# Expert weights requested in six 512-column transfers per expert in place of two

**Profile.** One profiled execution on the slowest core, in us unless ns is written; L12 is line 12 of the kernel. 1 busy time (PEld: TensorE's weight loads), 2 busy tenths in 40 slices (PEclk: granted clock), 3 DMA queues, 4 the chain that ended last, 5 costly groups with the idle time before them and its releaser, 6 DMA issues. The chain is left out here.

```text
span 1833.9 us, 29648 instructions
## 1 busy us (share of the span) xinstructions
PE 1567.0 (85%) x11040; PEld 1310.9 (71%) x11040; DVE 1099.8 (60%) x2361; ACT 647.1 (35%) x1056; POOL 623.5 (34%) x458
## 2 busy tenths in 40 slices
PE   3568998998998989989989874399999999999996
PEld 2256776776775866866767674399888888888885
DVE  3745366366464474573563534288777777777773
ACT  3233322332231232133133111255555555555452
POOL 2010013013122131130130130465666566657664
PEclk8679999999999999999999987699999999999998
DMA  9842353444334444533623564499999999999995
GB/s 366 306 185 93 120 205 99 152 169 156 124 142 160 154 150 136 182 131 122 219 93 120 190 235 167 123 272 274 255 264 259 264 252 256 257 263 260 260 266 85
DMA packets 89131, 356.97 MB, mean 195 GB/s; under 512 B 14208, under 2 KB 15632, under 8 KB 67856
## 3 DMA queue, kind: packets, MB, share of 16 engines
q1 hardware_dynamic: 56208, 287.62, 45.5%
q0 software_dynamic: 32768, 67.26, 16.6%
HBM read 294.28 MB, written 60.56 MB: 193 GB/s over the span
## 5 line engine op out<-in xcount | busy, mean ns | idle before, releaser
L545 POOL DMA_INDIRECT out<-e_y,table x128 | 239.0, 1867 | 214.2 <-issue 171.3
L339 PE MATMUL bank<-e_xt_hi,e_gu_hi 128*128 128x256 f32 x1024 | 296.2, 289 | 1.6 <-DVE e_xt_lo L1354 1.6
L341 PE MATMUL bank<-e_xt_hi,e_gu_lo 128*128 128x256 f32 x1024 | 291.6, 285 | 0.0
L340 PE MATMUL bank<-e_xt_lo,e_gu_hi 128*128 128x256 f32 x1024 | 291.5, 285 | 0.0
L484 POOL TENSOR_TENSOR rstd<-var_e,const 128x2 f32<-128x2 f32 (+1 forms) x40 | 66.1, 1658 | 636.4 <-DVE row_max L1213 374.4
L339 PE MATMUL bank<-normed_hi,cring 128*128 128x256 f32 x704 | 209.0, 297 | 26.4 <-DMA cring<-cw_split 13.9
L340 PE MATMUL bank<-normed_lo,cring 128*128 128x256 f32 x704 | 201.5, 286 | 0.0
L341 PE MATMUL bank<-normed_hi,cring 128*128 128x256 f32 x704 | 201.5, 286 | 0.0
L339 PEld LDWEIGHTS bank<-e_xt_hi,e_gu_hi 128*128 128x128 f32 x1024 | 198.1, 193 | 1.8 <-issue 1.8
L340 PEld LDWEIGHTS bank<-e_xt_lo,e_gu_hi 128*128 128x128 f32 x1024 | 198.3, 194 | 0.0
L341 PEld LDWEIGHTS bank<-e_xt_hi,e_gu_lo 128*128 128x128 f32 x1024 | 198.1, 193 | 0.0
(11 more groups left out here) (190 smaller groups left out, 2988.3 us busy)
## 6 DMA issues: line engine op xcount, KB each, us to landing
cring<-cw_split SPq DMA_DIRECT2D x88, 1024.0 KB, 5.2
e_w<-in_ew SPq DMA_DIRECT2D x64, 1024.0 KB, 5.8
cring<-cw_split SPq DMA_DIRECT2D x88, 512.0 KB, 4.9
e_w<-in_ew SPq DMA_DIRECT2D x64, 512.0 KB, 6.0
cw_split<-cring SPq DMA_DIRECT2D x11, 1536.0 KB, 6.0
cw_raw<-in_cw SPq DMA_DIRECT2D x11, 768.0 KB, 7.9
out<-resid SPq DMA_DIRECT2D x9, 512.0 KB, 2.9
weights<-in_gw SPq DMA_DIRECT2D x1, 4128.0 KB, 20.1
```

Of the source, the lines that this page charges most:

```text
L339: eng.matmul(out_, w_hi, m_hi, start=start, stop=False)
L340: eng.matmul(out_, w_hi, m_lo, start=False, stop=False)
L341: return eng.matmul(out_, w_lo, m_hi, start=False, stop=stop)
L545: eng.indirect_dma_start(out, bass.IndirectOffsetOnAxis(ap=table[:, e * HALVES + h, 0:1].bitcast(u32), axis=0), e_y[e % 2][:, h, :], None, ...
```

**Old kernel.**

| what | us |
|---|---|
| time, median of 3 runs | 1844.93 (1840.59 to 1845.34) |
| profiled execution, its own time | 1835.67 |
| profiled execution, span | 1833.9 |
| TensorE matmul busy | 1567.0 (85%) |
| VectorE busy | 1099.8 (60%) |
| ScalarE busy | 647.1 (35%) |
| GpSimd busy | 623.5 (34%) |
| DMA, mean over the span | 195 GB/s |

**Computes.**

```
x2 = x.reshape(T, d)                                    # T = 2048 tokens, d = 512
probs = softmax(x2 @ gate_w.T);  top_w, top_i = top_k(probs, 8)
# each expert takes up to C = 256 of its tokens, in order of arrival
xg[e] = tokens of expert e                              # (64, 256, 512)
h = silu(einsum('ecd,edf->ecf', xg, w_gate)) * einsum('ecd,edf->ecf', xg, w_up)   # f = 256
y = einsum('ecf,efd->ecd', h, w_down)
out[token] += weight * y                                # for every chosen (token, expert)
```

**Change tried.** Each expert's gate and up weights (2048 columns) are requested in four transfers of 512 columns, and its down weights (1024 columns) in two; a row of a transfer is 2 KB in place of 8 and 4 KB. The semaphores that ScalarE waits on count four and two transfers instead of one each. Buffers, bytes and the points at which the requests may be issued are the same.

```diff
-        GU, DN = 2 * KD * FE, (FE // P) * D
+        GU, DN, PIECE = 2 * KD * FE, (FE // P) * D, D
...
             def load_up(e):
-                eng.dma_start(e_w[e % 2][:, 0:GU], ew[e][:, 0:GU]).then_inc(e_gu_in[e % 2], 16)
+                for at in range(0, GU, PIECE):
+                    eng.dma_start(e_w[e % 2][:, at:at + PIECE], ew[e][:, at:at + PIECE]).then_inc(e_gu_in[e % 2], 16)
 
             def load_down(e):
-                eng.dma_start(e_w[e % 2][:, GU:WE_N], ew[e][:, GU:WE_N]).then_inc(e_d_in[e % 2], 16)
+                for at in range(GU, WE_N, PIECE):
+                    eng.dma_start(e_w[e % 2][:, at:at + PIECE], ew[e][:, at:at + PIECE]).then_inc(e_d_in[e % 2], 16)
...
-                eng.wait_ge(e_gu_in[par], loads(e, 2))
+                eng.wait_ge(e_gu_in[par], loads(e, 2, GU // PIECE))
...
-                eng.wait_ge(e_d_in[par], loads(e, 2))
+                eng.wait_ge(e_d_in[par], loads(e, 2, DN // PIECE))
```

**Forecast.** It took GpSimd's wait for scatter-add landings to bound the expert stage, with TensorE and DMA near full. Of a 43 us gain, DMA room left about half: 22 off 1845 gives 1823 us, 8 in 10 between 1793 and 1852.

**Outcome.** The edit cost 0.56% of the run time.

The kernel became slower: 1849.91 us (median of 20 runs) against 1838.93 us (20 runs of the kernel before, timed beside it), ratio 1.0056, 95% interval 1.0039 to 1.0073. (The ratios of this document are estimated from all the runs timed side by side and differ a little from the quotients of the medians.) The forecast was 22 us faster.

What follows compares the result with a forecast made beforehand.

Steps and rivals of the forecast that it cites:

- What set the pace: Expert stage: GpSimd's scatter-adds wait for the last pair to land, 6.9 us by median; about 2.8 us waiting per expert.
- The 6.9 us that the forecast gave for the landing: Expert stage: median landing time the forecast took for the last pair, before which GpSimd may not start the next.
- The first step that failed: Expert stage DMA queues: if served packet by packet, 2 KB weight packets let scatter-adds land 1 to 3 us sooner.
- The second step that failed: Expert stage: a scatter packet waiting behind only 2 KB of weights was taken to mean landing 1 to 3 us sooner.
- The third: SyncE, expert stage: four more issues per expert on an idle engine, plus more completion packets; no time charged.
- more than an expert's time to spare: Expert stage weights: they land later, but with more than an expert's time to spare.
- The sum: Expert stage: early pace would shrink 480 us by some 9%, 43 us; DMA room allows about half, so 22 us.
- The strongest way to the slower side: Expert stage: 2 KB weight reads at 0.16 us each make 12.2 us per expert, not 10; about 1970 us; slower overall 0.19.

**Why the prediction was wrong.**

What set the pace was read rightly. GpSimd may not start an expert's two scatter-adds (a pair) until those of the expert before have landed, and in 57 of the 58 periods looked at it starts 0.84 to 1.0 us after their last completion. (The 6.9 us that the forecast gave for the landing is one transfer's; the pair took 9.15.) With that wait moved back by one expert (odd experts added into another tensor, their sum left out of the output) the kernel before fell from 1842.88 to 1782.57 us, and the changed one to 1785.42 us, both a ratio of 0.9685 to the kernel before.

The main cause of the loss is that the gate and up weights are now asked for by four requests one after the other, 1.4 us from the first to the last start. Their tail is served while the scatter-adds are, and the pair's last completion comes later: 9.37 us after its start in place of 9.15. GpSimd's period, from one pair's start to the next, is that time plus 0.9 us, 10.32 us in place of 10.09, and over 63 periods that is some 14 us; from its first scatter-add to its last the expert stage grew by 13.1 us in the trace. That the cost sits in this cut is shown: cutting these weights alone took 1.0068 of the time before, cutting only the down weights 1.0013 (0.9990 to 1.0036). That it works through lateness is supported, not proven: one uncut request, 1.12 us later, took 1.0068 too, and between 6 and 8 us after a pair's start the weights held 5.0 of 16 DMA engines in place of 2.2, and 4.8 to 5.7 in the other kernels that were slower (the gate and up weights cut alone, the same six transfers with rows of 8 and 4 KB, the one late request).

The first step that failed: smaller packets were to let the scatter-adds land 1 to 3 us sooner. With 2 KB packets but two transfers per expert the time was unchanged (1.0005) and so were the first and the last of the pair's 32 completions (6.09 and 9.15 us after its start, 6.23 and 9.15 before). In the changed kernel the first completion did come 0.8 us sooner, but by the cut and not by the packets: six transfers with rows of 8 and 4 KB did the same (5.32 us). So the size of a row did not decide when the scatter-adds got their turn. The Trainium skill ("DMA: Bandwidth & Descriptors", section "Queues, rings and completion order") says that an engine drains a run of typically 9 to 17 descriptors from one queue before it turns to the next; the unchanged completions with 2 KB rows agree with a grain coarser than a row, but no run here shows its length.

The second step that failed: that a scatter-add which is served sooner lands sooner was taken for granted. GpSimd waits for the last completion of the two transfers, not for the first. Service was moved forward at the pair's head and taken away at its end, and only the end counts.

The third: four more issues on an idle SyncE were priced at nothing. SyncE had time for them, but the requests are in series, 0.43 us each by median. With that serial time the tail of the weights came into the scatter-adds' stretch. The forecast looked only at whether the weights would come too late for their own reader and gave them more than an expert's time to spare. They had 9.9 us before and 8.4 after, a little less than an expert's 10, and were in time, and still did harm.

The sum also took a DMA share of 0.92 to 0.96 for a limit. With the odd experts added into another tensor the same engines moved 285 GB/s in place of 251 and TensorE ran full, at 9.21 us per expert. The room was larger than thought; the change did not reach it. The strongest way to the slower side, dear 2 KB reads, was not what happened: a 2 KB weight packet took 84 ns by median and an 8 KB one 309, so four small ones cost 27 ns more. In the kernel with the 1.12 us delay the engines were idler than before (0.89 for 0.92 between 1500 and 1600 us), and it was just as slow as the cut ones.

What stays open: a request 1.87 us late, not 1.12, took 0.9863 of the time in five of its eight runs and 1863 to 1898 us in the other three, and no trace shows the five. So the time does not seem to grow steadily with lateness; that it matters where the weights fall against the scatter-adds is a reading, not shown. With the 1.12 us delay the first completion came at 6.56 us, not at 5.4 as with the change, so the two kernels share the late end and not the whole order of service. Whether a cut would cost something even if its requests left together was not tried.

**What to carry to other kernels.**

Where a stage's pace is a chain of issue, landing and next issue, price a change to any other transfer by what it does to the last completion in that chain, not to the first one and not to bytes or packets. Cutting a prefetch added the issuing engine's serial time to its arrival here; even with 8.4 us to spare for the data's own reader that ran into a transfer on the path. A high DMA share beside such a chain (0.92 here) is no proof of a bandwidth limit: move the wait back with a second destination and see.

**What the runs showed of the hardware.**

- Rows of 2 KB cost as good as nothing here: 84 ns per 2 KB packet and 309 ns per 8 KB packet by median; a kernel that differs in that alone took 1.0005 of the time (0.9981 to 1.0029).
- A scatter-add's instruction takes 1.6 us by median on GpSimd, but the pair's first completion comes 5.3 to 6.6 us after its start, although between 1 and 2 us after that start only 9 of the 16 engines are at work before and 11 with the change. One 2 KB packet of it takes 178 ns by median, twice that of a plain one.
- A delay of 1.12 us to a transfer that nobody waits for cost 0.7%. With one of 1.87 us five runs were 1.4% faster and three 1 to 3% slower, and why is not known.
